# Moving the dense heads' mask from VectorE to ScalarE and TensorE in a fused layer kernel

**Trace summary.** One profiled execution on the slowest core, in us unless ns is written; L12 is line 12 of the kernel. 1 busy time (PEld: TensorE's weight loads), 2 busy tenths in 40 slices (PEclk: granted clock), 3 DMA queues, 4 the chain that ended last, 5 costly groups with the idle time before them and its releaser, 6 DMA issues.

```text
span 5406.1 us, 66079 instructions
## 1 busy us (share of the span) xinstructions
PE 3769.9 (70%) x16088; PEld 2291.1 (42%) x16088; DVE 3567.8 (66%) x12821; ACT 2953.1 (55%) x7782; POOL 3838.0 (71%) x3654
## 2 busy tenths in 40 slices
PE   5345555668778867777788867777788846667766
PEld 2123333334445434445445534435445534444545
DVE  5687768877887687767777688767777745512211
ACT  4357545665565565575574565575575534434443
POOL 0377777777757677777777577777777777777773
PEclk6566666669879869868878868868879967878766
DMA  5244334342333343342343343342342222222220
GB/s 124 69 119 124 96 93 111 102 117 77 99 90 76 93 120 89 90 119 71 87 116 78 86 119 93 84 119 78 82 113 69 66 57 64 65 57 68 57 52 24
DMA packets 219537, 474.61 MB, mean 88 GB/s; under 512 B 76996, under 2 KB 89988, under 8 KB 218116
## 3 DMA queue, kind: packets, MB, share of 16 engines
q0 software_dynamic: 116736, 239.31, 17.4%
q1 hardware_dynamic: 102422, 231.08, 15.9%
HBM read 450.06 MB, written 20.05 MB: 87 GB/s over the span
## 4 chain that ended last, share of the span: by engine, by line
DVE 27%; PE 22%; POOL 21%; issue 14%; ACT 13%; DMA 2%; DVEq 1%; SPq 0%; POOLq 0%; ACTq 0%
POOL rows L684 21%; ACT rows L835 7%; PE small L1574 4%; DVE arena L1057 4%; PE wide L1542 3%; PE acc L1472 3%; PE s_bank L1484 2%; PE small L1558 2%; DVE arena L1046 2%; DVE arena L1040 2%; DVE hot_f L1224 2%; PE wide L1551 2%; DVE e_ring L1067 2%; PE wide L1410 1%; DVE rows L1306 1%
## 5 line engine op out<-in xcount | busy, mean ns | idle before, releaser
L684 POOL DMA_INDIRECT rows<-in_tables,row_i x3648 | 3837.5, 1052 | 1492.7 <-issue 1489.0
L835 ACT ACTIVATE rows<-rows,weight 128x128 f32<-128x128 f32 x3648 | 1088.9, 390 | 326.4 <-DMA rows<-in_tables,row_i 325.8
L1484 PE MATMUL s_bank<-turned_parts,select 128*128 128x384 bf16 x1920 | 480.8, 365 | 341.2 <-ACT e_ring L779 339.2
L1457 PE MATMUL ysum<-arena,fold 128*64 128x384 f32 x768 | 462.9, 696 | 272.6 <-DVE arena L1040 269.1
L1574 PEld LDWEIGHTS small<-rows,ident 128*128 128x128 f32 x3648 | 615.6, 261 | 58.0 <-issue 56.0
L1574 PE MATMUL small<-rows,ident 128*128 128x128 f32 x3648 | 628.6, 345 | 14.9 <-DVE rows L1306 14.7
L1472 PE MATMUL acc<-e_ring,t_ring 128*128 128x384 f32 x1280 | 601.6, 555 | 12.5 <-issue 12.5
L1306 DVE TENSOR_TENSOR rows<-rows 128x1024 f32<-128x1024 f32 x228 | 278.3, 1220 | 491.5 <-ACT rows L835 491.3
L1542 PE MATMUL wide<-k_t,q_t 64*128 64x512 f32 (+3 forms) x960 | 456.0, 594 | 94.4 <-issue 78.3
L1551 PE MATMUL wide<-ident,prob 128*128 128x128 f32 x1440 | 287.5, 346 | 312.6 <-ACT prob L821 312.0
L1067 DVE SCALAR_TENSOR_TENSOR e_ring<-m_bank,e_ring 128x384 f32<-128x384 f32 x640 | 352.0, 550 | 226.5 <-ACT e_ring L779 101.5
(11 more groups left out here) (175 smaller groups left out, 5672.4 us busy)
## 6 DMA issues: line engine op xcount, KB each, us to landing
b_ring<-bc_rows SPq DMA_DIRECT2D x192, 384.0 KB
c_ring<-bc_rows SPq DMA_DIRECT2D x192, 384.0 KB
rows<-in_tables,row_i POOLq DMA_INDIRECT x3648
t_ring<-in_dense_tables SPq DMA_DIRECT2D x160, 256.0 KB
bc_rows<-bc_f SPq DMA_DIRECT2D x48, 384.0 KB
arena<-in_x SPq DMA_DIRECT2D x11, 1024.0 KB, 9.9
arena<-in_x SPq DMA_DIRECT2D x3, 896.0 KB, 12.9
out<-out_s SPq DMA_DIRECT2D x36, 32.0 KB
```

What stands on the lines that cost most here:

```text
L684: nc.gpsimd.indirect_dma_start(rows[:, i % SLOTS, j, :], None, tables, bass.IndirectOffsetOnAxis(ap=row_i[:, g % AHEAD, at:at + 1], axis=0 ...
L835: last = nc.scalar.mul(rows[:, at, j, :], rows[:, at, j, :], weight[:, g % AHEAD, h, j:j + 1])
L1457: nc.tensor.matmul(ysum[DIM:P, 0:CH], fold[:], cy_r[u % 2], start=(p == 0), stop=(p == PAIRS - 1)).then_inc(y_summed, 1)
L1484: mm = nc.tensor.matmul(s_bank[:, 0:CH], select[:, c, :], turned_parts[:, n % 2, d, i, :], start=(i == 0), stop=(i == 2))
```

**Timings so far.**

| What | Before |
|---|---|
| Time, median of 3 runs | 5410.67 us (5403.39 to 5416.29) |
| Profiled execution, own time | 5407.95 us |
| Its span in the trace | 5406.1 us |
| Mean granted TensorE clock | 0.765 |
| PE busy | 3769.9 us (70%) |
| PE weight load busy | 2291.1 us (42%) |
| DVE busy | 3567.8 us (66%) |
| ACT busy | 2953.1 us (55%) |
| POOL busy | 3838.0 us (71%) |

**Computes.**

```python
def _pk(x, Wq_pk, pk_keys):            # 8 heads, 2 sides, 64 keys a side
    sim = einsum('pbnhd,pkhd->pbnhk', q, pk_keys)
    scores, idx = top_k(sim, 16)       # on each side
    score = scores[0][..., :, None] + scores[1][..., None, :]     # 256 pairs
    final_scores, pk_idx = top_k(score, 16)
    return softmax(final_scores), take_along_axis(index, pk_idx)

k = einsum('bnhk,bnhkd->bnhd', kv_scores, keys_table[ind])       # 16 rows of 4,096 a head
v = einsum('bnhk,bnhkd->bnhd', kv_scores, values_table[ind])
attn = softmax(where(causal, einsum('bihd,bjhd->bhij', q, k), neg))
out = einsum('bhij,bjhd->bhid', attn, v)
```

**Change tried.** VectorE's multiply by (rank sum > 16.5) is taken out. ScalarE makes `r = Relu(16384 * (16.5 - rank sum))` in bf16, which is zero for the pairs that stay, and TensorE adds `r` through an identity matmul to the scores in `s_bank`. The scores' parts are built with the opposite sign, so Exp with scale -1 gives the same numbers as before and zero where the penalty stands. The rank matmul and the Relu run one tick ahead of the scores, and the product with the table rows one tick after them instead of two; a chunk's 64 ticks have one empty tick ahead and two behind instead of three behind. `e_ring` has two buffers instead of three, and `r_ring` has two.

```diff
-E_SLOTS = 3
+E_SLOTS = 2
+R_SLOTS = 2
+FAR = 16384.0
-DENSE_LAG = 3
+DENSE_LAG = 2
...
# ScalarE
-                    nc.scalar.activation(e_ring[:, k % E_SLOTS, :], s_bank[:, 0:CH], ACT.Exp).then_inc(e_ready, 1)
+                    nc.scalar.activation(e_ring[:, k % E_SLOTS, :], s_bank[:, 0:CH], ACT.Exp, scale=-1.0
+                                         ).then_inc(e_ready, 1)
+                k = dense_at(x, -1)
+                if k is not None:
+                    act.wait_ge(m_ready, k + 1)
+                    ring_free(act, s_ready, k - R_SLOTS + 1)
+                    nc.scalar.activation(r_ring[:, k % R_SLOTS, :], m_bank[:, 0:CH], ACT.Relu, bias=far_cut,
+                                         scale=-FAR).then_inc(r_ready, 1)
...
# VectorE
-            def dense_tick(x):
-                k = dense_at(x, 1)
-                if k is not None:
-                    dve.wait_ge(e_ready, k + 1)
-                    dve.wait_ge(m_ready, k + 1)
-                    e = e_ring[:, k % E_SLOTS, :]
-                    nc.vector.scalar_tensor_tensor(e, m_bank[:, 0:CH], CUT, e, ALU.is_gt, ALU.mult
-                                                   ).then_inc(masked, 1)
...
# TensorE, spread_scores
-                done = dense_at(x, 2)
+                done = dense_at(x, 1)
...
-                    pe.wait_ge(masked, done + 1)
+                    pe.wait_ge(e_ready, done + 1)
...
                     for i in range(3):
-                        mm = nc.tensor.matmul(s_bank[:, 0:CH], select[:, c, :], turned_parts[:, n % 2, d, i, :],
-                                              start=(i == 0), stop=(i == 2))
-                    mm.then_inc(s_ready, 1)
+                        nc.tensor.matmul(s_bank[:, 0:CH], select[:, c, :], turned_parts[:, n % 2, d, i, :],
+                                         start=(i == 0), stop=False)
+                    pe.wait_ge(r_ready, k + 1)
+                    nc.tensor.matmul(s_bank[:, 0:CH], ident_b[:], r_ring[:, k % R_SLOTS, :], start=False, stop=True
+                                     ).then_inc(s_ready, 1)
# TensorE, spread_ranks
-                k = dense_at(x, 0)
+                k = dense_at(x, -1)
...
-                    ring_free(pe, masked, k)
+                    ring_free(pe, r_ready, k)
```

More of the change, by code:

```diff
@@ L112 @@
 DENSE_TICKS = len(DENSE_UNITS) * KEY_CHUNKS
-DENSE_LAG = 3
+DENSE_LAG = 2
+CHUNK_TICKS = len(DENSE_HEADS) * KEY_CHUNKS
 DENSE = []
-for _k in range(DENSE_TICKS):
-    DENSE += [_k] + [None] * DENSE_LAG * ((_k + 1) % (len(DENSE_HEADS) * KEY_CHUNKS) == 0)
+for _k in range(0, DENSE_TICKS, CHUNK_TICKS):
+    DENSE += [None, *range(_k, _k + CHUNK_TICKS)] + [None] * DENSE_LAG
 SCAN = []
@@ L179, in make_plan @@
         if k < len(DENSE):
-            units = len(DENSE_HEADS) * KEY_CHUNKS + DENSE_LAG
+            units = 1 + CHUNK_TICKS + DENSE_LAG
             n = DENSE_FROM + k // units
@@ L347, in program @@
         mean_w, wout = mean_wout[0:DIM, :], mean_wout[DIM:P, :]
-        one_eps = sb("one_eps", [P, 1])
-        ln_eps = sb("ln_eps", [P, 1])
+        biases = sb("biases", [P, 3])
+        one_eps, ln_eps, far_cut = (biases[:, i:i + 1] for i in range(3))
         w_eff = sb("w_eff", [P, STRIDE, DIM])
@@ L442, in program @@
         e_ring = sb("e_ring", [P, E_SLOTS, CH])
+        r_ring = sb("r_ring", [P, R_SLOTS, CH], BF16)
         t_ring = sb("t_ring", [P, TABLE_SLOTS, TABLE_PART, ROW])
@@ L512, in program @@
         m_ready = sem("m_ready")
-        masked = sem("masked")
+        r_ready = sem("r_ready")
         summed = sem("summed")
@@ L755, in scan_tick @@
                 act.wait_ge(lam2_ready, u + 1)
-                nc.scalar.activation(z_r[u % 2], z_r[u % 2], ACT.Ln, bias=one_eps[:], scale=-1.0
+                nc.scalar.activation(z_r[u % 2], z_r[u % 2], ACT.Ln, bias=one_eps, scale=-1.0
                                      ).then_inc(z_log, 1)
@@ L928, in _ @@
             nc.vector.memset(upad[:, 0:TAPS - 1], 0.0)
-            nc.vector.memset(one_eps[:], 1.0 + DECAY_EPS)
-            nc.vector.memset(ln_eps[:], LN_EPS)
+            nc.vector.memset(one_eps, 1.0 + DECAY_EPS)
+            nc.vector.memset(ln_eps, LN_EPS)
+            nc.vector.memset(far_cut, FAR * CUT)
             dve.wait_ge(weights_in, 16 * len(loads))
@@ L1124, in find_a @@
                         apart[:].rearrange("p d s k -> p s d k"),
+                        top_v[:].rearrange("p (s h) j -> p s h j", s=2)[:, :, last_two, 0:1].broadcast_to(by_side),
                         sims[:].rearrange("p (s h) k -> p s h k", s=2)[:, :, last_two, :],
-                        top_v[:].rearrange("p (s h) j -> p s h j", s=2)[:, :, last_two, 0:1].broadcast_to(by_side),
                         ALU.subtract))
@@ L1338, in gap @@
                         halve(g, new[1])
-                for i, (ticks, dense, pieces, chores) in enumerate(periods):
+                for i, (ticks, _, pieces, chores) in enumerate(periods):
                     scan_ticks(ticks)
-                    for _, x in dense[:1]:
-                        dense_tick(x)
                     gap(i)
@@ L1347, in step @@
                         row_max(tt, old[i // 3])
-                    for _, x in dense[1:]:
-                        dense_tick(x)
                     for c in chores:
@@ L1478, in spread_scores @@
                     n, d = DENSE_UNITS[unit]
-                    if c == 0 and d == 0:
-                        pe.wait_ge(wide_use.drained, wide_use.after(("prepare", 3 * n + 2)))
                     ring_free(pe, e_ready, k)
@@ L1493, in spread_ranks @@
                     n, d = DENSE_UNITS[unit]
-                    ring_free(pe, masked, k)
+                    if c == 0 and d == 0:
+                        pe.wait_ge(wide_use.drained, wide_use.after(("prepare", 3 * n + 2)))
+                    ring_free(pe, r_ready, k)
                     nc.tensor.matmul(m_bank[:, 0:CH], select[:, c, :], turned_parts[:, n % 2, d, 3, :],
```

**Forecast.** GpSimd's gathers were taken to bound the kernel over most of the span; winning about 25 us, a fifth of the 130 us lost to starvation, gave 5385 us, with 8 chances in 10 for 5325 to 5440 us.

**Effect.** Change in run time: +1.8%.

The changed kernel takes 5509.91 us (median of 4 runs, 5504.51 to 5510.09) against 5413.48 us (5403.39 to 5420.21) for the kernel before, on the same chip. The ratio is 1.0177, with a 95% interval of 1.0159 to 1.0195: 96 us slower. The profiled execution took 5510.09 us, its span is 5508.3 us. Its mean granted TensorE clock was 0.772, against 0.765 before, so the clock does not explain the loss.

The account below looks back on a forecast made before the run.

Parts of the forecast that it names:

- starved stretches: Windows around a batch's start where GpSimd lacks free row slots; two such windows lack 46 gathers, about 61 us.
- 130 us to be won: Estimated most that GpSimd's starved windows and smaller dips elsewhere could give back: near 130 us.
- The wait for the mask: TensorE's wait before a new rank matmul, 13.6 us in one starved stretch of 160 us, was to go.
- a wait for the Relu: Replaces the mask wait; ScalarE is less loaded than VectorE and the Relu runs a tick ahead; no size given.
- VectorE's relief: 640 masks of 550 ns, 352 us, leave VectorE, which also reaches its halvings and rankings sooner.
- a fifth of 130 us: Share of GpSimd's winnable time that the whole change was taken to win: about 25 us.
- the extra matmul: One more bf16 matmul a tick on TensorE, at most 365 ns, 234 us, nearly all under the gathers.
- The Relu's 314 us: 640 Relus added to ScalarE, priced like the same-shape Exp at 490 ns; nearly all under the gathers.
- The strongest way to the other side: ScalarE waits for a late rank matmul, weighs late; starved stretches lengthen 65 us, to about 5475 us; slower by over 0.2%: 0.25.

**Why the prediction was wrong.**

It said 5385 us, 5325 to 5440 us, and faster. The kernel became 96 us slower, 5509.9 against 5413.5 us.

The main cause is the shortened lag. A tick is one of 640 rounds in which TensorE makes scores, ScalarE takes their Exp and TensorE multiplies the result with 128 table rows. The change brings that product from two ticks behind the scores to one. Put back to two, with everything else of the change in place, the kernel takes 5414.3 us against 5416.1 us for the kernel before, a ratio of 1.000 (0.999 to 1.001): all of the loss. And the kernel before, with nothing changed but that its product waits for the newest Exp too, took 59 us longer.

The trace shows how it costs. At two ticks the product needs an Exp long done, and fills TensorE while the newest Exp runs; its idle time was 12.5 us in all. At one tick it needs the newest Exp, so TensorE idles until that is done, runs the product, and only then the next scores: 671 us of idle time ahead of the product, 450 us of them put down to the Exp. ScalarE, which takes the Exps and also weighs the gathered rows, comes later to the rows. From the end of a head's last gather to its first weighing took 15.2 us before, 20.7 us with the change and 15.1 us with the lag put back, so row slots come free later. GpSimd then has fewer gathers left to issue when it comes to a step of heads 6 and 7, in which no slot is freed, and its pauses over 1 us grow from 174 to 276 us; with the lag put back they are 169 us. That the lag sets the lateness and the pauses is shown by the run that put it back alone; that the way goes from the later scores over ScalarE's order of work to the later weighing is argued from the trace.

Point by point:

- **GpSimd bounds the kernel, and only its starved stretches can move.** This held, in both directions: the pauses grew by 103 us where the time grew by 96 us, and fell by 39 us where it fell by 28 us, with the lag put back and the Relu left out. The estimate of 130 us to be won stands beside 174 us of pauses before.
- **The wait for the mask goes, and a wait for the Relu comes in its place, which is cheap because the Relu runs ahead.** This is the step that failed. TensorE's wait for the mask did go, 327 us in all, and its wait for the Relu is only 28 us. But another wait came in its place that the prediction does not name, for the newest Exp: 450 us ahead of the product, where before 339 us of it stood behind the product, ahead of the scores. The prediction listed what each engine gains and loses in work, and did not ask, of each consumer, how many ticks it stands behind its producer. The diff had that number in one line: two became one.
- **VectorE's relief wins a fifth of 130 us, about 25 us.** With the lag put back and the Relu left out, so that nothing is masked, the kernel takes 5388.4 us, 28 us under the kernel before, with the extra matmul paid for. That the size agrees is luck: the fifth was a guess, and it was meant for the whole change, which with the lag put back wins nothing. Nor did it come from VectorE reaching its halvings sooner: their wait behind the weighing fell from 0.5 to 0.3 us a head, while the weighing itself began 2.8 us sooner (12.4 us behind the last gather, against 15.2 us).
- **The Relu's 314 us lie nearly all under the gathers.** Mis-sized twice. The Relu took 581 ns, not 490 ns, so 372 us. And it was not free: 26 us with the old lag, which eats the relief, and 79 us with the short one, where leaving it out brought the kernel from 96 us to 18 us over the kernel before. Cutting it to 48 of 384 columns took 179 us of work away and gave 47 us back.
- **The strongest way to the other side: ScalarE waits for a rank matmul that stands behind attention work.** That wait is there, 204 us. With the rank matmul moved ahead of the attention work it is zero, and 24 us come back. A real loss, but not the main one. The rest of that way came true, late weighing, late slots and longer pauses, with the short lag as its main cause; and the time went past the 5475 us named for it, as the pauses grew by 103 us and not by 65 us.

The costs do not add. Against the kernel before, the relief gives 28 us, the Relu alone takes 26 us, the short lag alone 45 us, and the two together another 53 us, which makes the loss of 96 us. Put otherwise, the lag costs 98 us with the Relu (5414.3 to 5509.9 us, each against its own runs of before) and 45 us without it (28 us under the kernel before to 18 us over); the Relu costs 79 us with the short lag and 26 us with the long one. With the change TensorE waits for the newest Exp in 237 of the 640 ticks and ScalarE for the scores in 123, and with the short lag the product is not at hand to fill TensorE's wait; that this is why the two costs feed each other is an argument from the trace, not a run. Setting the scores ahead of the product is not the same as the lag: it gave 30 us back, and the wait for the Exp moved ahead of the scores, where it came to 687 us. That the product then stands in the way of the attention work behind it is argued from the order, not shown.

**What to carry to other kernels.**

When a change drops a stage from a pipeline, look at the distance that is left between each producer and its consumer, not only at the work moved: a consumer brought one tick nearer can turn from filler under a wait into work behind it. To test that, restore the distance alone; another order at the same distance gave back less than a third. Leaving out one suspect and finding most of the loss gone doesn't settle the cause, as another suspect left out may give back all of it.

**What the runs showed of the hardware.**

- An activation from PSUM with a bias tile took longer than one without. Relu with the bias took 581 ns on 128 x 384, Exp without it 491 ns, and Relu with the bias on 48 columns 301 ns: 0.83 ns a column by the two Relus. That it is the bias and not the function shows in an Exp with a bias tile in the kernel before, 577 ns at the same size and types, 87 ns over the 490 ns of the Exp without one there. This row had the right price for the Relu, and the prediction took the wrong one:

```profile
L737 ACT ACTIVATE sig<-wide,nblam 128x384 f32<-128x384 f32 x12 | 6.9, 577 | 14.9 <-PE wide L1410 14.8
```

  The Trainium skill, "ScalarE: Activation LUTs", section "What ACT_TABLE_LOAD costs", gives 0.833 ns a column on top of about 280 ns with a bias from a tile and 186 ns with immediate operands: estimated from that page, 600, 506 and 320 ns. The runs agree within 20 ns, a little below each.
- In a quiet stretch of the kernel before (4,900 to 4,960 us) nearly every gather took 0.94 us, with 0.30 us to the next. By that pace 3,648 gathers are 4,524 us, an estimate, of the span of 5,406 us. No run here took less than 5,384 us, so how near to it the kernel could come is not shown.
